# Other places for the auxiliary jobs of a cross-attention loop, two transposes in one job, and the query's layer norm a batch ahead

**Profile.** How to read it: one execution, slowest core, us unless ns; L and a number is a source line. 1 busy time by engine, 2 the same in 40 slices (tenths; PEclk the granted TensorE clock), 3 DMA queues, 4 the chain that set the end, 5 groups by cost and what they waited for, 6 DMA issues and landing times.

```text
span 940.8 us, 38834 instructions
## 1 busy us (share of the span) xinstructions
PE 851.2 (90%) x14337; PEld 562.1 (60%) x14338; DVE 512.9 (55%) x1666; ACT 609.5 (65%) x643; POOL 293.1 (31%) x524
## 2 busy tenths in 40 slices
PE   5799999999999999999999999999999999937993
PEld 3456656566656556656565666666666666627893
DVE  6355665655556556656556556565565665452231
ACT  2467777777676776767676767767677677723451
POOL 3123323232232333232222332223333222222664
PEclk8899999999999999999999999999999999977997
DMA  7655555656555555555555565555555555666661
GB/s 180 151 133 132 124 125 141 141 140 143 133 126 125 139 140 131 134 126 128 122 136 141 140 142 136 130 124 134 140 134 136 128 129 123 180 178 201 197 189 29
DMA packets 145327, 130.78 MB, mean 139 GB/s; under 512 B 66754, under 2 KB 131341, under 8 KB 145164
## 3 DMA queue, kind: packets, MB, share of 16 engines
q1 hardware_dynamic: 139000, 121.58, 53.6%
q0 software_dynamic: 3136, 5.08, 2.0%
q10 hardware_dynamic: 3156, 3.69, 1.3%
HBM read 41.24 MB, written 8.68 MB: 53 GB/s over the span
## 4 chain that ended last, share of the span: by engine, by line
PE 62%; DVE 14%; issue 10%; POOL 5%; SPq 5%; DMA 2%; DVEq 1%; POOLq 0%; ACT 0%; ACTq 0%
PE ps L1164 20%; PE ps L1125 12%; PE ps L1081 11%; PE ps L1062 10%; DVE arena L674 3%; DVE arena L683 3%; POOL out_x L412 3%; POOL arena L409 2%; SPq L444 1%; PE ps L1088 1%; PE ps L1073 1%; SPq L427 1%; DVE arena L704 1%; PE ps L1068 1%; PE ps L1106 1%
## 5 line engine op out<-in xcount | busy, mean ns | idle before, releaser
L552 ACT ACTIVATE arena<-ps 128x1200 f32<-128x1200 f32 x512 | 571.4, 1169 | 252.1 <-PE ps L1125 251.9
L1164 PE MATMUL ps<-arena 128*17 128x200 f32 x6144 | 311.7, 336 | 0.0
L1164 PEld LDWEIGHTS ps<-arena 128*17 128x17 f32 x6144 | 154.5, 97 | 127.0 <-issue 60.7
L1125 PE MATMUL ps<-arena 64*128 64x100 bf16 x6144 | 195.4, 206 | 5.1 <-DMA arena<-arena 3.1
L1125 PEld LDWEIGHTS ps<-arena 64*128 64x128 bf16 x6144 | 156.0, 94 | 54.6 <-issue 25.6
L308 POOL TENSOR_TENSOR arena<-arena 128x512 bf16<-128x512 f32 (+1 forms) x96 | 106.2, 1106 | 223.0 <-DVE arena L690 223.0
L1062 PE MATMUL ps<-arena,wk_s 128*128 128x512 f32 (+1 forms) x192 | 106.2, 637 | 16.7 <-DMA arena<-in_ctxT 9.0
L704 DVE COPY arena<-ps 128x512 f32<-128x512 f32 (+1 forms) x96 | 62.0, 646 | 101.1 <-PE ps L1081 101.1
L1081 PE MATMUL ps<-wv_s,arena 128*128 128x128 f32 (+1 forms) x768 | 116.2, 291 | 0.0
L674 DVE CAST arena<-ps 128x512 bf16<-128x512 f32 (+1 forms) x96 | 63.2, 659 | 94.1 <-PE ps L1062 94.1
L352 POOL DMA_INDIRECT y_dram<-row,slot_i x32 | 33.9, 1061 | 228.9 <-DVE slot_i L794 211.4
(11 more groups left out here) (111 smaller groups left out, 612.8 us busy)
## 6 DMA issues: line engine op xcount, KB each, us to landing
arena<-arena SPq DMA_DIRECT2D x192, 192.0 KB, 3.9
arena<-arena SPq DMA_DIRECT2D x192, 169.0 KB, 3.4
arena<-in_ctxT SPq DMA_DIRECT2D x64, 256.0 KB, 3.6
arena<-arena SPq DMA_DIRECT2D x380, 25.0 KB, 1.9
arena<-in_ctxT SPq DMA_DIRECT2D x32, 210.0 KB, 2.6
arena<-in_pack SPq DMA_DIRECT2D x20, 259.0 KB, 2.8
arena<-y_dram SPq DMA_DIRECT2D x32, 128.5 KB, 2.6
arena<-in_pack ACTq DMA_DIRECT2D x12, 259.0 KB, 3.4
```

The lines of the kernel that those rows point to most:

```text
L552: nc.scalar.activation(probs[u % PSLOTS], ps[:, r:r + UB, 0:4 * N], ACT.Exp, scale=SCALE)\
L1125: return nc.tensor.matmul(ps[:, bank, c * N:(c + 1) * N], ks[t // HT][rows, j, t % HT * P:(t % HT + 1) * P], qs[t // HT][rows, j, :], star ...
L1164: last = nc.tensor.matmul(ps[q:q + VW, O_BANK, c:c + 2 * N], va[:, t, p, :], probs[u % PSLOTS][:, k, i * 2 * N:(i + 1) * 2 * N], start=(t ...
```

**Starting point.**

| what | value |
|---|---|
| time, median of 3 runs | 942.67 us (941.37 to 944.04) |
| the profiled execution: its time, its span | 942.64 us, 940.8 us |
| 100 to 800 us: PE, ACT, DVE, POOL busy | 668.5, 495.3, 416.6, 209.0 us |
| 100 to 800 us: granted TensorE clock | 1.00 |
| start of one row transpose (L1106) and of the next batch's | 401.70 and 427.08 us |
| DMA of the first half of the keys' operand, issue to landing | 3.9 us (median) |
| two weigh units (24 matmuls) and two score units (24) in the chain of waits | about 1.14 to 1.2 us and 0.67 us |

**Reference program.**

```
x:   32 batches x 100 rows x 128          ctx: 32 batches x 1444 rows x 128
# cross-attention, 16 heads of 8
q = layernorm(x) @ wq.T ;  k = ctx @ wk.T ;  v = ctx @ wv.T
attn = softmax(q k^T * 8**-0.5)           # per head, over 1444 keys
x = x + (attn v) @ wo.T + bo
# one of 8 experts for each row
n = layernorm(x) ;  assign = argmax(n @ centroids.T)
t = layernorm(n) * ln_g[assign] + ln_b[assign]
x = x + n + relu(t @ W1[assign] + b1[assign]) @ W2[assign] + b2[assign]
```

**Patch.** Jobs, slots and the query's norm.

The jobs get other slots, and VectorE evicts in the new order. T is no job of its own in the middle batches: OX transposes the normalized query too, into columns 128 on of the same bank, and one copy takes both. The query's layer norm is done three batches ahead instead of two, in other places of VectorE's and GpSimd's streams. The last auxiliary job, R2, gives its bank back after two operations of VectorE, before the output copy, and the three operations that need no bank come behind that copy. SyncE loads the third context chunk first and sends each part of the first half's key operand when that part is ready. The first four batches of x are loaded at the start instead of three.

```
-JOBS = ["K0", "OT", "OX", "K1", "O", "V2", "T", "V0", "K2", "V1", "R0", "R1", "Q", "R2"]
-SLOT = {"K0": 0, "OT": 2, "OX": 3, "K1": 4, "O": 5, "V2": 6, "T": 7, "V0": 8, "K2": 9, "V1": 11, "R0": 12, "R1": 13,
+JOBS = ["K0", "OT", "OX", "V2", "O", "K1", "V0", "R0", "K2", "V1", "R1", "Q", "R2"]
+SLOT = {"K0": 0, "OT": 2, "OX": 3, "T": 3, "V2": 4, "O": 5, "K1": 6, "V0": 8, "R0": 9, "K2": 10, "V1": 12, "R1": 13,
         "Q": 14, "R2": 15}
...
-        xn, xnT = sb("xn", [N, D]), sb("xnT", [D, N])
+        xn, both_T = sb("xn", [N, D]), sb("both_T", [D, 2, N])
+        oT, xnT = both_T[:, 0, :], both_T[:, 1, :]
...
             # GpSimd
-            def batch(b, other, rows_before, queries):
+            def batch(b, other, rows_before, ahead):
                 last_part(b + 1, other, 0)
-                if queries:
-                    query_norm(b + 2)
                 if rows_before is not None:
                     check_sums(b - 1)
+                    row_norm(b - 1)
                 last_part(b + 1, other, 1)
                 if rows_before is not None:
-                    row_norm(b - 1)
                     add_rows(b - 1, other, rows_before)
+                if ahead:
+                    query_norm(b + 3)
                 last_part(b + 1, other, 2)
...
             # SyncE
+            def first_key_operand(kb, par):
+                m0, mn = HALVES[0]
+                for r, (part, _) in enumerate(TERMS):
+                    if part == 2:
+                        sp.wait_ge(k_split, kb * KC + 2)
+                    else:
+                        sp.wait_ge(k_steps, kb * 2 * KC + (3 + part))
+                    sp.dma_start(ks[0][r:P:DR, :, 0:mn], kparts[par][:, part, m0:m0 + mn]).then_inc(ks_loaded[0], 16)
...
             def batch(b, other, kind):
+                sp.wait_ge(aux_ps, job(b, "V2", kind) + 1)
+                context(b + 1, 2)
                 sp.wait_ge(q_split, b + 2)
                 for side in range(SIDES):
                     sp.wait_ge(sc_ps[side], b * UNITS + (2 * UNITS + UNITS // 2))
                 query_operand(b + 1, other, 0)
-                sp.wait_ge(aux_ps, job(b, "V2", kind) + 1)
-                context(b + 1, 2)
-                key_operand(b + 1, other, 0)
+                first_key_operand(b + 1, other)
...
             # VectorE
+            def take_both(n):
+                dve.wait_ge(aux_ps, n + 1)
+                nc.vector.tensor_copy(both_T[:, :, :], ps[:, AUX_BANK, 0:2 * P].rearrange("p (k n) -> p k n", k=2)[:, :, 0:N])\
+                    .then_inc(aux_free, 1)
...
-            def place_rows(b, par, link, n):
+            def place_rows(link, n):
                 dve.wait_ge(aux_ps, n + 1)
                 link(nc.vector.tensor_tensor(place[:, :], ps[0:N, AUX_BANK, 0:E], run[:, :], ALU.add))
+                nc.vector.tensor_tensor(run[:, :], run[:, :], ps[0:N, AUX_BANK, E:2 * E], ALU.add).then_inc(aux_free, 1)
+                dve.wait_ge(aux_free, n + 1)
+
+            def pick_rows(par, link):
                 link(nc.vector.tensor_tensor(picked[:, :], place[:, :], onehot[:, :], ALU.mult))
                 link(nc.vector.tensor_reduce(slot_f[:, :], picked[:, :], AX.X, ALU.add))
                 nc.vector.tensor_copy(slot_i[par][:, :], slot_f[:, :]).then_inc(r_slot, 1)
-                nc.vector.tensor_tensor(run[:, :], run[:, :], ps[0:N, AUX_BANK, E:2 * E], ALU.add).then_inc(aux_free, 1)
-                dve.wait_ge(aux_free, n + 1)
...
             # VectorE's batch after the change, a middle batch
             split_keys(b + 1, other, 0, K0)
             normalize(b - 1, OT)
             take_both(OX)
             take_values(b, 2, V2)
             rlink = residual(b - 1, b - 1, O)
             high_keys(b + 1, other, 1, K1, AUX_BANK)
             row_variance()
             rest_keys(b + 1, other, 1, AUX_BANK)
             middle_keys(other, 1, K1)
             row_norm(b - 1, rlink)
             xlink = query_stats(b + 3, b + 3)
             take_values(b + 1, 0, V0)
             y_variance()
             query_variance()
             take_yT(R0)
             split_keys(b + 1, other, 2, K2)
             query_norm(b + 3, b + 3)
             y_norm(b - 1, other)
             take_values(b + 1, 1, V1)
             add_bias(b + 3, b + 3, xlink)
             choose(b - 1, rlink, R1)
             split_queries(b + 2, par, Q)
             place_rows(rlink, R2)
             copy_out(b)
             pick_rows(other, rlink)
...
             # TensorE
+            def turn_both(kb, n):
+                pe.wait_ge(aux_free, n)
+                pe.wait_ge(x_norm, kb + 1)
+                nc.tensor.transpose(ps[:, AUX_BANK, P:P + N], xn[:, :], ident_s[0:N, 0:N])
                 nc.tensor.transpose(ps[:, AUX_BANK, 0:N], o_norm, ident_s[0:N, 0:N]).then_inc(aux_ps, 1)
```

More of the change, by code:

```diff
@@ L85 @@
     "before": ["K0", "K1", "T", "Q", "K2", "V0", "V1", "Ta", "Qa"],
-    "first": [n for n in JOBS if n[0] in "VKTQ"],
+    "first": ["K0", "T", "V2", "K1", "V0", "K2", "V1", "Q"],
     "middle": JOBS,
-    "late": [n for n in JOBS if n[0] not in "TQ"],
+    "late": [n for n in JOBS if n != "Q"],
     "last": [n for n in JOBS if n[0] in "OR" or n == "V2"],
@@ L121 @@
 PACK = 2 + FC + F
-ARENA = 22216
+ARENA = 22116
 def build(nc, x, ctxT, wqT, wkT, wvT, woT, bo, centT, pack, w2, b2, ident, rank, headmask, lower, ids, first_row,
@@ L209, in build @@
         probs = [cut([P, UB, 4 * N]) for _ in range(PSLOTS)]
-        o_raw, o_norm, oT = cut([P, 4 * N]), cut([N, D]), cut([D, N])
+        o_raw, o_norm = cut([P, 4 * N]), cut([N, D])
         cut = Carver()
@@ L228, in build @@
         consts = [("wk", wk_s[:, :], wkT),
-                  ("x0", x_s[:, 0:3, :], x[0:3].rearrange("b n d -> n b d")), ("ident", ident_s[:, :], ident),
+                  ("x0", x_s[:, 0:4, :], x[0:4].rearrange("b n d -> n b d")), ("ident", ident_s[:, :], ident),
                   ("wq", wq_s[:, :], wqT), ("wv", wv_s[:, :], wvT), ("bo", bo_s[:, :], bo),
@@ L232, in build @@
                   ("rank", rank_s[:, :], rank), ("run", run[:, :], first_row),
-                  ("x1", x_s[:, 3:B, :], x[3:B].rearrange("b n d -> n b d")),
+                  ("x1", x_s[:, 4:B, :], x[4:B].rearrange("b n d -> n b d")),
                   ("ids", ids_s[:, :], ids), ("pad", pad_s[:, :], pad_row),
@@ L379, in _ @@
             query_norm(1)
+            query_norm(2)
             batch(0, 1, None, True)
@@ L389, in _ @@
                 batch(i * 2 + 2, 1, i, True)
-            batch(B - 3, 0, B // 2 - 2, True)
+            batch(B - 3, 0, B // 2 - 2, False)
             batch(B - 2, 1, B // 2 - 2, False)
@@ L468, in _ @@
             sp.wait_ge(pads_done, 6)
[L469 to L475, removed]
+            first_key_operand(0, 0)
             sp.wait_ge(q_split, 1)
@@ L647, in take_xT @@
                 dve.wait_ge(aux_ps, n + 1)
-                nc.vector.tensor_copy(xnT[:, :], ps[:, AUX_BANK, 0:N]).then_inc(aux_free, 1)
+                nc.vector.tensor_copy(xnT, ps[:, AUX_BANK, 0:N]).then_inc(aux_free, 1)
             def split_queries(kb, par, n):
@@ L814, in raise_flag, with batch @@
                 nc.vector.tensor_scalar(flag[:, :], bok[:, :], -1.0, 1.0, ALU.mult, ALU.add).then_inc(flag_ready, 1)
-            def batch(b, par, kind):
+            def batch(b, par, kind, ahead=True):
                 names = KINDS[kind]
@@ L820, in batch @@
                 other = 1 - par
+                ahead = ahead and queries
                 if keys:
                     split_keys(b + 1, other, 0, job(b, "K0", kind))
-                if queries:
-                    xlink = query_stats(b + 2, b + 2)
                 if previous:
                     normalize(b - 1, job(b, "OT", kind))
-                if queries:
-                    query_variance()
-                if previous:
+                if previous and queries:
+                    take_both(job(b, "OX", kind))
+                elif previous:
                     take_oT(job(b, "OX", kind))
[L831 to L835, removed]
+                else:
+                    take_xT(job(b, "T", kind))
+                take_values(b, 2, job(b, "V2", kind))
                 if previous:
                     rlink = residual(b - 1, b - 1, job(b, "O", kind))
-                take_values(b, 2, job(b, "V2", kind))
+                if keys:
+                    high_keys(b + 1, other, 1, job(b, "K1", kind), AUX_BANK)
                 if previous:
                     row_variance()
-                if queries:
-                    take_xT(job(b, "T", kind))
+                if keys:
+                    rest_keys(b + 1, other, 1, AUX_BANK)
+                    middle_keys(other, 1, job(b, "K1", kind))
                 if previous:
                     row_norm(b - 1, rlink)
+                if ahead:
+                    xlink = query_stats(b + 3, b + 3)
                 if keys:
@@ L848, in batch @@
                     y_variance()
+                if ahead:
```

(38 more changed lines are left out.)

**Effect.** The changed kernel takes 903.22 us (median of 4 runs, 901.89 to 905.60); the kernel before took 943.36 us beside it. The profiled execution spans 901.4 us where the one before spanned 940.8, so 39.4 us went.

A forecast was written before the change was run, and what follows sets the result against it. The prediction took TensorE, idling in waits for one auxiliary bank, to bound the kernel. Waits of 0.85 us and merge of 0.15 us a batch gave 29 us over 29 batches, less about 1 us: 915 us, between 906 and 927.

The forecast's parts named there:

- TensorE's waits for the bank bound the loop: TensorE bounds the kernel, idling about 1.14 us a batch, nearly all in three waits for the one auxiliary bank.
- the three waits that the forecast named: From 100 to 800 us: 12.6 us before the output projection, 8.5 before the row transpose, 7.4 before the first key chunk.
- the waits were sized from idle records: TensorE's waits for the auxiliary bank, 1.03 us a batch, were expected to give back 0.85 us.
- the merge of the two transposes: Merging removes a 0.30 us job; behind its twin it should still cost about half, so 0.15 us goes.
- 1.5 us at the start: Before the middle batches: a longer start was expected to cost about 1 us.
- the moved query work: The query work moves into idle VectorE time and was counted as nothing.
- terms may be added up: Waits of 0.85 us and merge of 0.15 us were summed to 1.0 us a batch, 29 us over 29 middle batches.
- The remnants: A remnant of wait stays where the output job follows the third value job across two weighs; no separate size given.
- the wider copy of both transposes: The copy that takes both transposes out of the bank was said to have little slack; no size given.
- The forecast had counted R0 as free: The row transpose no longer follows a value job across one pair of score units; no separate size given.
- The way to the slower side: Second key chunk split some 4 us later; first-half operand 1.2 us late gives about 948 us; 0.06 chance for slower.
- the 3 us claimed: Slack before the next batch's scores want the keys' first-half operand, counted as about 3 us.

**Why the prediction was right in direction and too small.**

**The main cause.** TensorE had been standing still for one shared PSUM bank, and in the new order the work between two jobs covers the time that VectorE takes to empty it. TensorE's idle time fell from 1.15 to 0.17 us a batch, and of the 1.31 us that a batch became shorter 1.14 are waits for that bank, read from start to start (each job's start against the same step without a wait), and 0.15 the transposes' own time. Undoing the places one at a time brings the waits back: the second key chunk (K1) and the third value chunk (V2) in their old slots, with the old orders of SyncE and GpSimd, cost 21 us (ratio to the kernel before 0.9803 instead of 0.9583); the row transpose (R0), third key chunk and second value chunk in theirs cost 11 us (0.9699). Freeing the rank bank early in the kernel before, alone, gave 7.6 us (0.9920).

**That TensorE's waits for the bank bound the loop** was right, and so were the three waits that the forecast named, before the output job, the row transpose and the first key chunk: they fell from 1.29 to 0.30 us a batch, from start to start.

**The step that failed first: the waits were sized from idle records, at 0.85 of 1.03 us a batch.** An idle record is the time that the profile shows TensorE idle ahead of a job. A wait costs more than its idle record. The output job's record is 0.45 us where its start comes 0.52 late; the row transpose's is 0.32 and 0.39, the first key chunk's 0.26 and 0.38. In the profile the ends of matmuls are modelled: 24 weighs show 1.21 us, yet the next group starts after 1.14, so part of a wait hides in the record ahead of it. The Trainium skill, "Perfetto Trace Analysis", "Identifying the Most-Contended Engine", calls matmul busy time a poor measure of how close a kernel is to roofline, because pipelined matmuls look smaller in the trace. How close this kernel is to roofline no run here shows; that the records are not TensorE's own time, its trace does show, by 0.07 us for 24 weighs. The three waits were worth 1.29 us and gave back 0.99, not 0.85. That is 4 of the 12 us by which the forecast of 915 was too high.

**The second: the merge of the two transposes (of the output, OX, and of the query, T) was sized as half a transpose, 0.15 us a batch.** That part measured 0.15 us (0.47 for the two jobs, 0.32 merged). What was left out is that a job that goes takes its wait along: T waited 0.14 us behind the third value chunk, and its idle record had shown only 0.07. That is another 4 us. The rest of the gap is about 1 us of small shifts at other jobs, 1.5 us at the start, which was counted as 1 us longer and came out 0.5 us shorter, and 1.2 us behind the middle batches.

**The third, in the other direction: the moved query work was counted as nothing.** In the changed kernel the query's statistics stand right ahead of the eviction of the first value chunk (V0):

```profile
425.24 0.29 DVE L632 BATCH_NORM_STATS2 x_stats<-x_s 100x6 f32 x1
425.32 1.21 PE L1205 MATMUL ps<-arena 128*17 128x200 f32 x24
425.75 0.69 DVE L710 COPY arena<-ps 128x512 f32<-128x512 f32 x1 [0.22 <-DVE x_stats L632]
```

That eviction starts 0.43 us behind the start of the weighs that follow V0, where it was 0.20 in the kernel before. The row transpose, next to use the bank, waits 0.16 us a batch for it, 4.6 us in 29 batches. The delay of 0.23 us would account for all of that wait; it is read from the trace, and no run has moved the statistics alone.

**That terms may be added up** was taken for granted, and the runs speak against it. The merge in the old order, with the query's norm a batch ahead, gave nothing (943.92 us, ratio 0.9996): the third key chunk (K2) then waits 0.37 us, because the row's norm and the query's statistics delay the eviction of V0 and no T job gives them time. The trace puts most of that delay on the statistics (the norm is done at 420.97 us, they at 421.42), but no run separates the two. With the merge undone in the new order the kernel takes 29 us more (ratio 0.9891), because T then has to stand behind the second key chunk and waits 0.60 us, and R0 waits 0.23 us longer. The sum for the whole change came out within 12 us although its terms have no fixed prices, which is in part luck.

**The remnants** that the forecast named were small: the output job still starts 0.06 us late behind the third value chunk, and the wider copy of both transposes makes nothing wait. The largest remnant was not named: the 0.16 us of R0 behind V0. The forecast had counted R0 as free, since it no longer stands behind a value job across one pair of score units.

**The way to the slower side** that the forecast named, the first half of the keys' operand landing too late, did not happen in the changed kernel: from 100 to 770 us it shows no wait for them. It is real, though. With K1 and V2 alone put back and the new orders of SyncE and GpSimd kept, the scores waited 1.06 us a batch for that operand, and together with a slowed VectorE operation the kernel took 986.40 us. The forecast's own terms put the price of such a delay, 1.2 us a batch, at 949 to 950 us and not at 948. The slack of the changed kernel is also smaller than the 3 us claimed, as its trace shows (SyncE's issue of the first-half keys, the scores that want them, and the shortest, median and longest time that these six took to land):

```profile
400.10 3.81 SPq L451 DMA_DIRECT2D arena<-arena  x6
...
408.91 0.73 PE L1166 MATMUL ps<-arena 64*128 64x100 bf16 x24
...
DMA to landing us min/median/max: 2.7/3.8/4.2
```

The last of the six is issued at 403.4 and takes the longest, 4.2 us, so it lands at 407.6, about 1.4 us ahead of the scores. In the nine batches from 300 to 500 us this slack is 1.1 to 1.5 us.

**What to carry to other kernels.**

Where one engine's jobs share a buffer that another engine empties, write beside each job the time of its eviction and beside each gap the work that covers it, and permute the jobs until every gap is long enough; price a wait from start to start against the same step without a wait, not from the idle record. Do not add up parts of such a reordering: a job that is removed may have given time to a later eviction, work put ahead of an eviction can make the next job wait, and queue orders on other engines (here SyncE's and GpSimd's) belong to the arrangement that they were made for. Parts that lean on each other are moved together, as the slots of K1 and V2 with those two orders: the new orders with the old slots cost 81 us, both put back 21. A part that leans on no other can go alone, as the bank freed early, which gave 7.6 us by itself.

**What the runs showed of the hardware that was not expected.**

VectorE's normalizing operation on 100 x 128 float32 values (a tensor and two column scalars, all in SBUF) takes 0.33 to 0.35 us by itself and 1.15 to 1.19 us when GpSimd's subtraction of 128 x 512 values runs beside it: it ends with that, within 0.1 us (417.36 and 417.26 us in the changed kernel with K1 and V2 put back, 415.59 and 415.50 with the query's transpose a job of its own again). It looks like waiting for the other to finish, not like sharing. Beside the same GpSimd subtraction (416.25 to 417.41 us in the kernel before with the merge alone) VectorE's addition of a PSUM operand and its batch statistics, of the same 100 x 128 values, kept their 0.29 us each. The Trainium skill, "Trainium Architecture — The Big Picture", "What this means for kernel authors", says that VectorE and GpSimd share a port pair under an exclusive lock and not by splitting bandwidth; the operations that were held up agree with this, as they ended within 0.1 us of GpSimd's. In the changed kernel the same happens to `row` (1.01 us, 0.34 before), where VectorE has time to spare, as the next eviction shows:

```profile
406.39 1.02 POOL L309 TENSOR_TENSOR arena<-arena 128x420 bf16<-128x420 f32 x1 [1.90 <-DVE arena L696]
406.48 1.01 DVE L782 TENSOR_SCALAR row<-y_s,y_mv,y_rstd 100x128 f32<-100x128 f32 x1
407.69 0.69 DVE L710 COPY arena<-ps 128x512 f32<-128x512 f32 x1 [0.20 <-PE ps L1115]
```

Also, each of these DMAs held SyncE's issue for about 0.63 us (six in 3.75 to 3.81 us), so what stands ahead in that queue is itself a delay: six transfers put ahead of the keys are nearly 4 us.
